# GpSimd writes the channel mixing's mixed rows for the first two rounds of attention groups

### What is the reference?

```python
xn = _layernorm(x, axis=-1)
x = x + _L1_attn_ref(xn, L1_attn_w_qkv, L1_attn_w_out) + _L1_ffn_ref(xn, L1_ffn_W_r, L1_ffn_W_k, L1_ffn_W_v, L1_ffn_mu_r, L1_ffn_mu_k)

def _L1_ffn(x, W_r, W_k, W_v, mu_r, mu_k):
    x_prev = jnp.concatenate([jnp.zeros((B, 1, C), x.dtype), x[:, :-1, :]], axis=1)
    xr = mu_r * x + (1.0 - mu_r) * x_prev
    xk = mu_k * x + (1.0 - mu_k) * x_prev
    r = jax.nn.sigmoid(jnp.einsum('btc,dc->btd', xr, W_r))
    k = jnp.einsum('btc,dc->btd', xk, W_k)
    k_act = jnp.square(jax.nn.relu(k))
    return r * jnp.einsum('btc,dc->btd', k_act, W_v)
```

### Which lines change?

GpSimd no longer writes the scaled weights of the channel mixing (two of the five pairs in `mix`). Instead, after it has written the rows of `shift_row`, it writes the mixed rows themselves, for each of four chunks of 512 tokens: the difference of the tokens and the previous tokens, that difference times `mu_k` and times `mu_r`, and both plus the previous tokens; five instructions on 128x512 float32. They go to `buf_a` and `buf_b`, where `relu` and `gate` later put their results. TensorE then makes each projection of rounds 0 and 1 with one matmul on the plain weights, at the first of its two units, after it has waited for the chunk's mixed rows. The squares of the key projection, also GpSimd's, come after all mixed rows in its program.

```diff
--- before.py
+++ after.py
@@ -121,7 +121,7 @@
         before = sb("before", [P, P])
         vec = sb("vec", [P, 7])
         wts = sb("wts", [P, 7, C])
-        mix = sb("mix", [P, 5, 2, C])
+        mix = sb("mix", [P, 3, 2, C])
         wqkv = sb("wqkv", [P, 3 * C])
         wo1 = sb("wo1", [P, C])
         wo_last = sb("wo_last", [P, C])
@@ -177,6 +177,7 @@
         spare = sb("spare", [P, E * C])
         b2 = spare[0:TPC * E, 0:TPC * C]
         hotT = spare[0:TPC * E, TPC * C:TPC * C + NC * P]
+        step_back = spare[:, 0:CH]
 
 
         rb = sb("rb", [P, E])
@@ -521,8 +522,6 @@
             mix_weight(0, 0, 2)
             mix_weight(1, 1, 3)
             mix_weight(2, 2, 4)
-            mix_weight(3, 4, 5)
-            mix_weight(4, 5, 6)
 
             def take(i):
                 pool.indirect_dma_start(xr[i], None, rows, bass.IndirectOffsetOnAxis(ap=take_row[:, i:i + 1], axis=0),
@@ -552,6 +551,23 @@
             pool.wait_ge(S["shift_known"], 1)
             for g in range(G):
                 pool.tensor_scalar(shift_row[:, g, :], row_const[:, 0, :], row_shift[:, g:g + 1], None, ALU.add).then_inc(S["rows_set"], 1)
+
+            def mixed_rows(j):
+                c, prev = slice(1 + CH * j, 1 + CH * (j + 1)), slice(CH * j, CH * (j + 1))
+                pool.wait_ge(S["xT_ready"], NC + j + 1)
+                pool.wait_ge(S["shifted"], 1)
+                step(pool.tensor_tensor(step_back, xnT[:, c], xnT[:, prev], ALU.subtract))
+                settle()
+                step(pool.tensor_scalar(buf_a[:, prev], step_back, vec[:, 6:7], None, ALU.mult))
+                step(pool.tensor_scalar(buf_b[:, prev], step_back, vec[:, 5:6], None, ALU.mult))
+                settle()
+                step(pool.tensor_tensor(buf_a[:, prev], buf_a[:, prev], xnT[:, prev], ALU.add))
+                step(pool.tensor_tensor(buf_b[:, prev], buf_b[:, prev], xnT[:, prev], ALU.add))
+                settle()
+                pool.sem_inc(S["mix_ready"], 1)
+
+            for j in range(NC):
+                mixed_rows(j)
 
             def square(j):
                 pool.wait_ge(S["relu_ready"], j + 1)
@@ -1495,23 +1511,18 @@
                 for t in range(TPC):
                     project_tile(b, j, t)
 
-            def mix_half(b, w, j, half, done):
-
-                if half == 0:
-                    pe.matmul(bank[b], mix[:, w, 0, :], xnT[:, 1 + CH * j:1 + CH * (j + 1)], start=True, stop=False)
-                else:
-                    pe.matmul(bank[b], mix[:, w, 1, :], xnT[:, CH * j:CH * (j + 1)], start=False, stop=True).then_inc(done, 1)
-
             def channel_mix(k, i):
 
                 r, g = divmod(k, G)
                 b = 7 - k % 2
                 if i == 0:
                     pe.wait_ge(S["v_read"], NV * (k + 1))
-                if r == 0:
-                    mix_half(b, 4, g, i, S["fk_mm"])
-                if r == 1:
-                    mix_half(b, 3, g, i, S["fr_mm"])
+                if r == 0 and i == 0:
+                    pe.wait_ge(S["mix_ready"], g + 4)
+                    pe.matmul(bank[b], wts[:, 5, :], buf_a[:, CH * g:CH * (g + 1)], start=True, stop=True).then_inc(S["fk_mm"], 1)
+                if r == 1 and i == 0:
+                    pe.wait_ge(S["mix_ready"], g + 4)
+                    pe.matmul(bank[b], wts[:, 4, :], buf_b[:, CH * g:CH * (g + 1)], start=True, stop=True).then_inc(S["fr_mm"], 1)
                 if r == 2 and i == 0:
                     pe.wait_ge(S["kact_ready"], g + 1)
                     pe.matmul(bank[b], wts[:, 6, :], buf_a[:, CH * g:CH * (g + 1)], start=True, stop=True).then_inc(S["fkv_mm"], 1)
```

### What did one profiled run look like?

How to read it: one execution, slowest core, us unless ns; L and a number is a source line. 1 busy time by engine, 2 the same in 40 slices (tenths; PEclk the granted TensorE clock), 3 DMA queues, 4 the chain that set the end, 5 groups by cost and what they waited for, 6 DMA issues and landing times.

```text
span 560.6 us, 10395 instructions
## 1 busy us (share of the span) xinstructions
PE 509.2 (91%) x3875; PEld 163.5 (29%) x3875; DVE 460.0 (82%) x583; ACT 494.4 (88%) x514; POOL 80.7 (14%) x103
## 2 busy tenths in 40 slices
PE   6998998689999999999999998989898999999986
PEld 6547998542111111111111111111111112121212
DVE  7699994673998989898988898998999888989822
ACT  2289775189999999999999999999999999999994
POOL 7247777240010000000000000000000000000000
PEclk9998999799999999999999999999999999999999
DMA  8324664216200000000000000000000000001000
GB/s 255 113 64 127 181 173 104 77 39 163 61 5 2 6 1 6 1 5 4 5 5 2 5 1 6 1 6 0 6 1 6 2 6 0 6 1 43 3 23 20
DMA packets 17234, 21.52 MB, mean 38 GB/s; under 512 B 3324, under 2 KB 10270, under 8 KB 17184
## 3 DMA queue, kind: packets, MB, share of 16 engines
q1 hardware_dynamic: 15712, 18.29, 12.1%
q0 software_dynamic: 1472, 2.56, 1.8%
HBM read 12.51 MB, written 3.60 MB: 29 GB/s over the span
## 4 chain that ended last, share of the span: by engine, by line
PE 35%; ACT 33%; issue 20%; DVE 7%; DMA 3%; POOL 1%; SPq 1%; ACTq 0%; DVEq 0%; POOLq 0%
ACT probs L684 29%; PE psum L1414 15%; PE psum L1452 7%; PE psum L1282 3%; PE psum L1268 2%; DVE region_q L1048 1%; PE psum L1503 1%; PE psum L1501 1%; PE psum L1177 1%; PE psum L1489 1%; DMA buf_b<-rows,take_row 1%; DVE stats L735 1%; ACT region_k L591 1%; ACT region_k L589 1%; SPq L348 1%
## 5 line engine op out<-in xcount | busy, mean ns | idle before, releaser
L684 ACT ACTIVATE probs<-psum 128x1536 f32<-128x1536 f32 x312 | 422.3, 1525 | 5.7 <-PE psum L1452 5.2
L1414 PE MATMUL psum<-probs,v_aug 128*9 128x512 f32 x1868 | 250.8, 595 | 0.0
L1452 PE MATMUL psum<-region_k 32*128 32x512 f16 x1024 | 130.5, 384 | 31.7 <-ACT probs L684 28.3
L1048 DVE SCALAR_TENSOR_TENSOR region_q<-region_q 128x1536 f32<-128x1536 f32 x90 | 157.0, 1745 | 0.9 <-issue 0.4
L1452 PEld LDWEIGHTS psum<-region_k 32*128 32x128 f16 x1024 | 31.4, 91 | 271.8 <-ACT probs L684 237.7
L1030 DVE TENSOR_SCALAR region_q<-psum 128x512 int32<-128x512 f32 x90 | 61.7, 686 | 15.0 <-PE psum L1452 14.7
L1054 DVE SCALAR_TENSOR_TENSOR wkv_in<-region_q 128x1536 f32<-128x1536 f32 x30 | 52.6, 1753 | 0.6
L1414 PEld LDWEIGHTS psum<-probs,v_aug 128*9 128x9 f32 x1868 | 28.9, 88 | 64.1 <-issue 50.5
L1414 PE MATMUL psum<-wkv_in,v_aug 128*9 128x512 f32 x180 | 31.1, 594 | 0.0
L1036 DVE TENSOR_SCALAR region_q<-region_q 128x1536 int32<-128x1536 int32 x30 | 28.8, 960 | 2.1
L1040 DVE TENSOR_SCALAR region_q<-region_q 128x1536 int32<-128x1536 int32 x30 | 28.8, 960 | 1.0
(11 more groups left out here) (190 smaller groups left out, 391.2 us busy)
## 6 DMA issues: line engine op xcount, KB each, us to landing
region_q<-in_expert_w SPq DMA_DIRECT2D x23, 256.0 KB, 2.7
region_k<-wkv_in SPq DMA_DIRECT2D x18, 128.0 KB, 2.7
region_q<-in_expert_w SPq DMA_DIRECT2D x1, 2048.0 KB, 9.7
xs<-in_x SPq DMA_DIRECT2D x4, 256.0 KB, 3.7
rows<-xn SPq DMA_DIRECT2D x4, 256.0 KB, 5.9
buf_b<-moe SPq DMA_DIRECT2D x4, 256.0 KB, 3.8
xn<-y_work SPq DMA_DIRECT2D x60, 16.0 KB
out<-xs SPq DMA_DIRECT2D x3, 256.0 KB, 2.4
```

Source lines behind the costliest of these rows:

```text
L684: act.activation(pair_probs[:, s:s + w, :], psum[:, b:b + w, :], ACT.Exp, scale=math.log(2.0) / UNIT).then_inc(S["exps_done"], 1)
L1048: step(dve.scalar_tensor_tensor(v_sum, v_sum if i else v_mant, EXP_POLY[i], v_mant, ALU.add, ALU.mult))
L1414: return pe.matmul(bank[6 + k % 2][32 * h:32 * h + HD + 1, :], v_aug[:, kt, HG * (k % G) + h, :], p, start=(kt == 0), stop=(kt == (KM if k ...
L1452: return pe.matmul(bank[b], k_stack[rows, g, P * kt:P * (kt + 1)], q_stack[rows, g, r * CH:(r + 1) * CH], start=True, stop=True)
```

### What were the times without the change?

| what | value |
|---|---|
| median of 3 runs | 563.37 us (562.46 to 564.38) |
| the profiled execution's own time | 562.31 us |
| its span in the profile | 560.6 us |
| TensorE busy | 509.2 us, 91% |
| VectorE busy | 460.0 us, 82% |
| ScalarE busy | 494.4 us, 88% |
| GpSimd busy | 80.7 us, 14% |
| exponentials on ScalarE (L684) | 422.3 us in 312 instructions |

### Faster or slower?

Slower: a run takes 1.3% more time than it did.

The change makes the kernel slower: 570.53 us (568.44 to 573.73, 4 runs) against 563.6 us, a ratio of 1.0128 (95% interval 1.0103 to 1.0153). Measured once more, beside the first experiments and on the same chip, it was 568.28 us against 563.89 us, 1.0077 (1.005 to 1.0103). The span of its first profile is 566.6 us, 6.0 us more than before, and its own time 570.83 us, so that 4.2 us instead of 1.7 lie outside the span.

The account below looks back on a forecast made before the run. ScalarE was taken as the attention's limit, TensorE close behind. The single matmuls were to save 2.0 us of ScalarE's waits; part was taken off for a one-in-four chance of VectorE being held back, giving 561.8 us, range 559.8 to 565.8.

Parts of the forecast that it names:

- The gain from one matmul in place of two: Attention, rounds 0 and 1: ScalarE's waits fall from 0.38 to 0.12 us a group, eight times, 2.0 us in all.
- The gate's waits: Attention: ScalarE's 0.6 us waiting for the gate's matmul, part of the 2.0 us; that matmul comes three units earlier.
- No matmul waits for the mixed rows: Rounds 0 and 1: chunks take 6.5 us each from 123.6, done about 150; first needed near 149, others a group later each.
- The writes of scaled weights that fall away: GpSimd's removed weight writes: they lie where GpSimd has time; no size given.
- The step that failed: Attention's first groups: GpSimd and VectorE exclude each other; VectorE's delay weighed as a one-in-four chance, part of 2.0 us taken off.
- a rival: First groups: VectorE held back about 1 us in some seven instructions, 5 us late; ScalarE loses some 4 us; 565.5 us; one in four.

### Why was the prediction wrong?

**What slowed the kernel.** GpSimd's twenty instructions, which write the mixed rows, hold VectorE up in the first group. VectorE's instructions on SBUF alone became longer (two 128x1536 scalar_tensor_tensors from 3.54 to 4.73 us, the int32 tensor_scalars from 0.96 to as much as 1.84 and 1.90 us), and the first `relu`, VectorE's read of the key projection that frees a PSUM bank for the next group's products, came 3.9 us late. TensorE waited 0.88 us for a late score read and 2.69 us for `relu`, and then had the lower clock for a while (0.57 over 8 us). ScalarE, the limit, waited 5.6 us instead of 0.7: of the 4.9 us more, 3.9 came by 163.6 us, with TensorE's two waits and its first slow products, and 1.0 right after, while TensorE still ran at the lower clock. What the clock alone cost isn't shown. In the six profiles in which TensorE waited 2.0 to 2.7 us for `relu`, its granted clock from 160 to 168 us was 0.57 to 0.84; in the four in which it did not, it was 1.00. With that GpSimd work alone added to the kernel before, and its results unused, ScalarE waited 5.5 us there and the kernel took 568.35 us against 563.89. The Trainium skill, in "SBUF — State Buffer", section "Who interferes with whom", says that a VectorE instruction with two SBUF inputs, or in a mode that takes both ports, and a GpSimd instruction that reads SBUF exclude each other, while a VectorE instruction outside those modes with at most one SBUF input does not contend. The trace agrees in the main: VectorE's reads of PSUM took 0.68 us beside GpSimd's instructions as without them, and the others grew on both sides, GpSimd's tensor_tensor from 1.02 to 2.27 us and its tensor_scalar from 1.57 to 2.94 us. One VectorE instruction with two SBUF inputs, at 152.53 us, did not grow (1.74 us).

**The gain from one matmul in place of two, forecast at 2.0 us, was right in size, less so in its course.** With the single matmuls alone, and the mixed rows left unwritten, the kernel took 561.68 us against 563.89, 0.9967 of before (0.9954 to 0.9979), 1.9 us less. But ScalarE's waits, from which the 2.0 us were worked out, fell by 1.3 us, from 3.3 to 2.0 us over the first eight groups: 0.25 us a group is left, not the 0.12 us of the four groups that had one matmul from the start. The time's interval holds both sizes. The gate's waits (0.6 us) went, as forecast; in the change itself, from 172 to 347 us, all of ScalarE's waits fell from 2.6 to 1.3 us.

**No matmul waits for the mixed rows: right.** The first single matmul waited 0.88 us, but for VectorE's score read. GpSimd's work was to take 26 us, to about 150 us; it took 34 us, from 125.6 to 159.5 us. The first chunk of 512 tokens took 6.8 us (6.5 forecast), the fourth, beside VectorE, 11.4 us.

**The writes of scaled weights that fall away: no gain was forecast, and none shows.** With them written again the kernel took 1.0088 of the kernel before (1.0065 to 1.0111), the change without them 1.0077 (1.005 to 1.0103) in its second measurement.

**The step that failed: the sum put almost nothing for VectorE being held up.** The prediction had seen the row in which GpSimd's instruction took 2.48 instead of 1.04 us and had concluded that the two engines exclude each other. Yet its forecast of 561.8 us took 1.6 of the 2.0 us of the matmuls' gain off the 563.4 us before, so that VectorE's delay counted in it for 0.4 us at most. That delay stood in a rival, with an "if" and one chance in four: VectorE some 5 us late, ScalarE losing 4 us, 565.5 us. That is what happened in the first group (3.9 us late, 4.9 us lost). The range, up to 565.8 us, just held that end; what carried the measured 570.53 us beyond it stands in the two paragraphs that follow. The row of the kernel before left VectorE's side open: there GpSimd's instruction came second, and what VectorE did next read PSUM (156.53 us, 0.71 us). Eight of the twenty new instructions began after 142 us, where VectorE works almost without a pause and `relu` has about half a microsecond to spare: with the rows of three chunks written by GpSimd `relu` was 1.1 us late, and TensorE waited 0.6 us for it.

**2.4 us outside the span were in no term.** The change's time exceeds the profile's span by 4.2 to 4.3 us, that of the kernel before by 1.8. GpSimd's work alone (1.77 us) and the single matmuls alone (2.34 us) do not bring this. With sixteen idle waits more in TensorE's program, and ScalarE's waits in the first group almost unchanged (4.7 us), it is 1.77 us again, and with sixty-four 1.71 us; the first of these kernels took 565.63 us against 562.85, 2.8 us more, near the 2.1 us that the rival had. So these microseconds seem to belong to the length or the place of TensorE's program, not to the work. That is not fully shown: the unaltered change was not run beside the kernels with more waits, and by the whole time they (1.0061 and 1.0070 of before) cannot be told from the change (1.0077, interval 1.005 to 1.0103). Why one length costs these microseconds stays open; the profile doesn't reach there.

**The rest of the first measurement is not the change's, as far as the runs show.** In its first profile 2.1 us were lost before 142 us, with a granted clock of 0.79 between 16 and 24 us; in a second profile of the same kernel the clock there was 1.00, and beside the kernel before the change cost 4.4 us instead of 6.9.

**Where the work falls decides.** With only the first two of the four chunks by GpSimd, done by 137.3 us while VectorE still has pauses, the kernel took 562.39 us against 563.89, 0.9978 of before (0.9964 to 0.9993): no VectorE instruction grew. With three chunks `relu` was 1.1 us late and the time 563.99 us against 562.77.

### What carries over to other kernels?

Before work goes to an idle GpSimd, look at what VectorE does in the same microseconds. Here VectorE's reads of PSUM lost nothing beside GpSimd (0.68 us), while its instructions on SBUF alone and GpSimd's own were held up (0.96 to 1.90 us, 1.02 to 2.27 us); a row that shows one of the two held up is reason to expect it of the other. Then follow the late engine to the next semaphore on the critical engine's path; here 3.9 us of lateness became 4.9 us of waiting, the last of it while TensorE had the lower clock. And compare the time with the span: what differs only outside the span (here 2.4 us) may be the program's length and not the work.

### What did the runs show of the hardware that was not expected?

GpSimd's tensor_scalar on 128x512 float32, with one tensor input, took 1.57 us and its tensor_tensor, with two, 1.02 to 1.28 us. The exclusion is not total: one scalar_tensor_tensor began at 152.53 us, inside a GpSimd tensor_scalar that the profile shows from 150.49 to 153.43 us, and took its usual 1.74 us. And with 16 wait instructions more in TensorE's program the time outside the span was 1.77 us, not the 4.2 us of the change measured apart from it.
